# Two layers of cross-attention over 64 sequences: a third of the q and k restack transfers issued by ScalarE

### What does this kernel compute?

```python
# first layer
h = layer_norm(x, ln1_g, ln1_b)
x = x + mha(h, h, h, sa_wq, sa_wk, sa_wv, sa_wo, causal=True)
h = layer_norm(x, ln2_g, ln2_b)
x = x + mha(h, encoder_output, encoder_output, ca_wq, ca_wk, ca_wv, ca_wo, causal=False)
h = layer_norm(x, ln3_g, ln3_b)
x = x + (relu(h @ ffn_w1 + ffn_b1) @ ffn_w2 + ffn_b2)
# second layer
xq, ctx = layer_norm(x, qn_w, qn_b), layer_norm(context, cn_w, cn_b)
q, (k, v) = heads(xq @ q_w), heads(ctx @ kv_w)
attn = softmax(where(xa_mask, -max, q @ k.T * D ** -0.5))
x = x + (attn @ v) @ proj_w + proj_b
h = layer_norm(x, n2_w, n2_b)
x = x + gelu(h @ fc1_w + fc1_b) @ fc2_w + fc2_b
```

### What was edited?

The second copy of `q_hi` (block 2 of `qs`) and the two halves of the second copy of `k_hi` (block 1 of `ks`) are issued by ScalarE, right after it has evicted that part, instead of by SyncE. SyncE keeps two transfers for q and four for k. The bytes, the waits of TensorE and everything else stay as they were.

```diff
+        def key_rows(v, a, c, e, part):
+
+            n, row = keys_of(a), 32 * c + DK * e
+            src = part[P // 2 * e:P // 2 * (e + 1), 0:KT * n].rearrange("p (k n) -> p k n", k=KT)
+            return v.ks[row:row + DK, :, e, 0:n].bitcast(F32), src.bitcast(F32)
...
                 elif what[0] == "split" and what[1] == "q":
 
-                    for c, part in ((0, v.q_hi), (2, v.q_hi), (1, v.q_lo)):
-                        signal = v.lo_ready if part is v.q_lo else v.f_ready
-                        if c != 2:
-                            sp.wait_ge(signal.sem, signal.value(seq, what[1:]))
-                        sp.dma_start(v.qs[32 * c:32 * c + 32, :, :].bitcast(F32), part.bitcast(F32))\
-                            .then_inc(v.q_loaded.sem, 16)
+                    sp.wait_ge(v.f_ready.sem, v.f_ready.value(seq, what[1:]))
+                    sp.dma_start(v.qs[0:32, :, :].bitcast(F32), v.q_hi.bitcast(F32)).then_inc(v.q_loaded.sem, 16)
+                    sp.wait_ge(v.lo_ready.sem, v.lo_ready.value(seq, what[1:]))
+                    sp.dma_start(v.qs[32:64, :, :].bitcast(F32), v.q_lo.bitcast(F32)).then_inc(v.q_loaded.sem, 16)
                 elif what[0] == "split" and what[1] == "k":
-                    n = keys_of(what[2])
-                    for c, part in ((0, v.k_hi), (1, v.k_hi), (2, v.k_lo)):
+                    for c, part in ((0, v.k_hi), (2, v.k_lo)):
                         signal = v.lo_ready if part is v.k_lo else v.f_ready
-                        if c != 1:
-                            sp.wait_ge(signal.sem, signal.value(seq, what[1:]))
+                        sp.wait_ge(signal.sem, signal.value(seq, what[1:]))
                         for e in range(2):
...
                     act.activation(hi, bank_of(v, what)[:, 0:width], ACT.Copy).then_inc(v.f_ready.sem, 1)
+                    if what[0] == "q":
+                        act.wait_ge(v.f_ready.sem, v.f_ready.value(seq, what))
+                        act.dma_start(v.qs[64:96, :, :].bitcast(F32), v.q_hi.bitcast(F32)).then_inc(v.q_loaded.sem, 16)
+                    elif what[0] == "k":
+                        act.wait_ge(v.f_ready.sem, v.f_ready.value(seq, what))
+                        for e in range(2):
+                            dst, src = key_rows(v, what[1], 1, e, v.k_hi)
+                            act.dma_start(dst, src).then_inc(v.k_loaded.sem, 16)
```

More of the change, by code:

```diff
@@ L472, in step @@
                 elif what[0] == "split" and what[1] == "q":
-                    for c, part in ((0, v.q_hi), (2, v.q_hi), (1, v.q_lo)):
-                        signal = v.lo_ready if part is v.q_lo else v.f_ready
-                        if c != 2:
-                            sp.wait_ge(signal.sem, signal.value(seq, what[1:]))
-                        sp.dma_start(v.qs[32 * c:32 * c + 32, :, :].bitcast(F32), part.bitcast(F32))\
-                            .then_inc(v.q_loaded.sem, 16)
+                    sp.wait_ge(v.f_ready.sem, v.f_ready.value(seq, what[1:]))
+                    sp.dma_start(v.qs[0:32, :, :].bitcast(F32), v.q_hi.bitcast(F32)).then_inc(v.q_loaded.sem, 16)
+                    sp.wait_ge(v.lo_ready.sem, v.lo_ready.value(seq, what[1:]))
+                    sp.dma_start(v.qs[32:64, :, :].bitcast(F32), v.q_lo.bitcast(F32)).then_inc(v.q_loaded.sem, 16)
                 elif what[0] == "split" and what[1] == "k":
-                    n = keys_of(what[2])
-                    for c, part in ((0, v.k_hi), (1, v.k_hi), (2, v.k_lo)):
+                    for c, part in ((0, v.k_hi), (2, v.k_lo)):
                         signal = v.lo_ready if part is v.k_lo else v.f_ready
-                        if c != 1:
-                            sp.wait_ge(signal.sem, signal.value(seq, what[1:]))
+                        sp.wait_ge(signal.sem, signal.value(seq, what[1:]))
                         for e in range(2):
[L487 to L491, removed]
+                            dst, src = key_rows(v, what[2], c, e, part)
+                            sp.dma_start(dst, src).then_inc(v.k_loaded.sem, 16)
                 elif what[0] == "c":
```

### Where does the old version spend its time?

The page is one execution under the profiler, slowest core; times in us unless marked ns, Lnnn a source line. Parts: engine busy times, 40 slices in busy tenths (PEclk is TensorE's granted clock), DMA queues, the critical chain, the costliest instruction groups (busy, mean ns, idle before and its releaser), DMA issues. The chain is left out here.

```text
span 7170.1 us, 137970 instructions
## 1 busy us (share of the span) xinstructions
PE 5680.4 (79%) x43904; PEld 4988.6 (70%) x43904; DVE 3995.0 (56%) x9425; ACT 2534.0 (35%) x4992; POOL 1199.3 (17%) x1484
## 2 busy tenths in 40 slices
PE   5878877878887887788788785788878787878787
PEld 4767767766766766676676674677777777777777
DVE  5555555555555555555555554555555555555555
ACT  2333333333333333333333332333333333333333
POOL 0111111111111111111111111222222222222222
PEclk8888888888988888888898887888898888888888
DMA  3333333233333333323323332222222222222221
GB/s 62 54 55 54 48 57 56 44 57 56 50 51 56 54 48 56 56 44 56 56 46 54 56 46 49 45 41 41 41 42 46 46 41 41 41 41 46 47 41 32
DMA packets 369593, 351.06 MB, mean 49 GB/s; under 512 B 155696, under 2 KB 294352, under 8 KB 369104
## 3 DMA queue, kind: packets, MB, share of 16 engines
q1 hardware_dynamic: 369104, 344.41, 29.6%
HBM read 59.00 MB, written 33.55 MB: 13 GB/s over the span
## 5 line engine op out<-in xcount | busy, mean ns | idle before, releaser
L728 DVE TENSOR_REDUCE L_neg<-L_ring 128x4 f32<-128x480 f32 (+2 forms) x1792 | 1132.0, 669 | 1149.4 <-PE L_ring L868 638.3
L601 ACT ACTIVATE L_probs<-L_ring 120x512 f32<-120x512 f32 (+1 forms) x1792 | 965.8, 598 | 1047.2 <-PE L_ring L903 894.4
L868 PE MATMUL L_ring<-L_ks,L_qs 96*128 96x240 f32 x2048 | 549.6, 386 | 871.8 <-DMA L_qs<-L_probs 629.0
L868 PEld LDWEIGHTS L_ring<-L_ks,L_qs 96*128 96x128 f32 x2048 | 443.7, 280 | 915.8 <-issue 872.8
L528 POOL TENSOR_TENSOR L_rstd<-L_rstd,L_minus_half 128x2 f32<-128x2 f32 (+1 forms) x384 | 279.0, 727 | 4139.9 <-DVE L_rstd L683 4139.9
L790 PE MATMUL L_ring<-L_ht_hi,L_w_hi 128*128 128x256 f32 x2048 | 614.9, 300 | 115.7 <-DVE L_ht_lo L712 115.7
L581 ACT ACTIVATE L_split<-L_ring,L_b 128x256 f32<-128x256 f32 x1024 | 429.4, 470 | 757.0 <-PE L_ring L790 748.2
L790 PE MATMUL L_acc<-L_w_hi,L_big_hi 128*128 128x256 f32 x2048 | 627.7, 307 | 49.5 <-DVE L_big_lo L712 49.4
L903 PE MATMUL L_ring<-L_qs,L_ks 98*120 98x256 f32 (+1 forms) x3072 | 622.8, 302 | 8.3 <-DMA L_qs<-L_c 8.3
L790 PE MATMUL L_acc<-L_w_hi,L_big_lo 128*128 128x256 f32 x2048 | 603.1, 295 | 0.0
L790 PE MATMUL L_acc<-L_w_lo,L_big_hi 128*128 128x256 f32 x2048 | 602.6, 294 | 0.0
(11 more groups left out here) (155 smaller groups left out, 13708.9 us busy)
## 6 DMA issues: line engine op xcount, KB each, us to landing
L_qs<-L_probs SPq DMA_DIRECT2D x576, 256.0 KB, 6.8
L_ks<-L_probs SPq DMA_DIRECT2D x384, 128.0 KB, 7.3
L_ks<-L_probs SPq DMA_DIRECT2D x768, 60.0 KB, 2.6
L_xin<-in_x SPq DMA_DIRECT2D x64, 256.0 KB, 2.8
middle<-L_x SPq DMA_DIRECT2D x64, 256.0 KB, 7.0
L_xin<-middle SPq DMA_DIRECT2D x64, 256.0 KB, 5.7
out<-L_x SPq DMA_DIRECT2D x64, 256.0 KB, 6.2
L_cin<-in_ctx SPq DMA_DIRECT2D x128, 120.0 KB, 2.7
```

The source lines that it names most:

```text
L601: act.activation(probs_of(v, (a, g))[0:rows, 512 * n:512 * n + 512], bank_of(v, (*what, n))[0:rows, :], ACT.Exp, scale=DK ** -0.5).then_in ...
L728: dve.tensor_reduce(out, scores, AX.X, ALU.max, negate=True).then_inc(v.maxed.sem, 1)
L868: last = pe.matmul(halves[u], qs[:, n, u * P:(u + 1) * P], ks[:, n, :, 0:CTX], start=u == 0, stop=not masked and u == 1)
```

### How fast was the old version?

| what | value |
|---|---|
| three runs, us | 7164.69, 7162.09, 7144.86 (median 7162.09) |
| span of the profiled execution, us | 7170.1 |
| PE busy | 5680.4 us, 79% |
| VectorE (DVE) busy | 3995.0 us, 56% |
| ScalarE (ACT) busy | 2534.0 us, 35% |
| mean granted TensorE clock | 0.880 |
| transfers `L_qs<-L_probs` | 576 of 256 KB, all issued by SyncE (SPq) |
| transfers `L_ks<-L_probs` | 384 of 128 KB and 768 of 60 KB, all issued by SyncE |
| PE `L_ring` L868 waiting for `L_qs<-L_probs` | 629.0 us in 127 waits |
| PE `L_ring` L874 waiting for `L_qs<-L_probs` | 161.9 us in 33 waits |

### Faster or slower?

The edit cost 1.8% of the run time.

The kernel became slower: 7281.91 us median (7269.23 to 7288.4, four runs) against 7160.71 us (the kernel before with a fourth run), a ratio of 1.0177 (95% interval 1.016 to 1.0194). The profiled execution has a span of 7286.6 us.

What follows compares the result with a forecast made beforehand. It took TensorE to wait for restacked q and k, bounded by full DMA engines near 130 GB/s. Second layer 1.3 - 0.65 = +0.65 us for 64 sequences, about +42 us, first layer 0: 7200 us, range 7020 to 7250.

Steps and rivals of the forecast that it cites:

- the direction: Whole kernel: slower by over 0.3% was the likeliest outcome, chance 0.42, with 7200 us predicted.
- this mechanism: Second layer: two k issues ahead of ScalarE's heads eviction push it, the q product and q_hi back by about 1.3 us.
- The strongest rival of the prediction: Both layers' restack: two queues beat 130 GB/s, saving about 1.7 and 0.6 us a sequence; faster by over 0.3%, chance 0.38.
- the size in the second layer: Second layer: net +0.65 us for each of 64 sequences, about +42 us.
- Both terms: Second layer, each sequence: about 1.3 us lost by two ScalarE issues, 0.65 us saved as q skips SyncE's sixth k issue.
- nothing lost in the first layer: First layer: change of 0 us expected.
- The first of these reasons: First layer restack: at an unchanged rate, 127 GB/s with full DMA engines, the same bytes end at the same time.
- The second reason: First layer: TensorE does not hang on ScalarE as in the second layer, so 0 us expected.

### Why was the prediction wrong?

**The cause.** The kernel is 121 us slower, by the profiles 71.3 us of it in the second layer and 46.1 in the first, because ScalarE issues two k transfers right after it evicts k, ahead of its next eviction. In the second layer that is the eviction of another sequence's heads, and TensorE's fixed order has the transposes of these heads ahead of the q product. Its wait for the heads grew from 78.7 to 171.4 us over the run. With ScalarE held up by two idle evictions instead, and no transfer moved, the second layer lost 82.9 us; with the change it lost 71.3. With the same transfers issued by the same engines, but the k issues put off until after the next eviction, the kernel took 7050.73 us: the change turned from 1.8% slower to 1.4% faster than before by the order of ScalarE's work alone. For the second layer each step of the chain is measured; the first layer's loss goes away by the same order, but its chain is known only in part.

**Right: the direction, and this mechanism.** The prediction forecast slower as likeliest, by the heads eviction being pushed back in the second layer. It also said that the transfers would take no less time on two queues. That holds in the second layer: the traces, averaged over 58 to 60 sequences of the second layer, give 8.33 us from SyncE's first q issue to the first maximum before and 8.33 us after, and 8.31 to 8.34 us in the four runs that moved parts of the transfers or only held up ScalarE. The Trainium skill ("DMA: Bandwidth & Descriptors", section "Issuing engines are not separate DMA queues") says that transfers from different engines run on the same 16 DMA engines, and that more issuers save only issue time; the trace agrees for the second layer, with the 8.33 us of both kernels. The strongest rival of the prediction, faster data on two queues with 7060 us, did not come.

**Wrong: the size in the second layer.** The sum was 1.3 us for two issues less 0.65 us saved at SyncE, +0.65 us a sequence or +42 us. Both terms were off. By the same averages, with the time counted from the start of the k eviction:

| mean, us | before | after | after, k issues put off |
|---|---|---|---|
| heads eviction starts | 0.27 | 1.75 | 0.27 |
| q_hi eviction starts | 3.50 | 5.43 | 3.10 |
| first q issue by SyncE | 4.56 | 6.05 | 3.72 |
| first maximum starts | 12.90 | 14.38 | 12.05 |
| next k eviction, from that maximum | 30.16 | 29.81 | 28.89 |

The heads slipped by 1.48 us, not 1.3: the two issues took 1.23 us, but they started only when the k eviction had ended, where the heads eviction had followed 0.27 us after its start. q_hi slipped by 1.93 us, more than the heads. SyncE, with two k issues fewer, gave back 1.06 - 0.62 = 0.44 us, the time from the start of the q_hi eviction to the first q issue, not 0.65. So the first maximum came 1.48 us later; 0.35 us came back afterwards. That leaves 1.13 us a sequence, and 61 sequences make 69 of the measured 71.3 us. q_hi slipped further than the heads since TensorE's clock fell during the longer wait in most sequences: in 49 of 61 it came more than 3.2 us after the heads, against 19 before and none with the k issues put off. Timeline and windows of such a sequence after the change:

```profile
6023.03 0.60 ACT L598 ACTIVATE L_heads<-L_acc 128x512 f32<-128x512 f32 x1 [1.38 <-issue]
6023.75 1.11 PE L938 MATMUL L_ring<-L_ident,L_heads 128*128 128x128 f32 x4 [2.52 <-ACT L_heads L598]
...
6027.46 0.60 ACT L547 ACTIVATE L_probs<-L_ring 128x512 fp32r<-128x512 f32 x1 [3.84 <-PE L_ring L781]
```

```profile
6022.00:6023.00 1.00, 0.00 (x0) 0.00 (x0) 0.09 (x1) 0.00 (x0) 0.00 (x0) 0.98 0.04 12
6023.00:6024.00 1.00, 0.25 (x1) 0.25 (x2) 0.00 (x0) 0.60 (x1) 0.00 (x0) 0.50 0.67 193
6024.00:6025.00 1.00, 1.00 (x6) 1.00 (x6) 0.10 (x1) 0.00 (x0) 0.00 (x0) 0.50 0.55 102
6025.00:6026.00 1.00, 1.00 (x7) 1.00 (x6) 0.65 (x3) 0.00 (x0) 0.00 (x0) 0.50 0.22 62
```

The clock falls while TensorE stands idle. The q product follows at a granted clock of 0.50, which is 1.2 GHz, with 6 or 7 matmuls a microsecond. q_hi is evicted 4.43 us after the heads; in another sequence after the change (5979.60 to 5982.43), which had as long a wait, 2.51 us, but kept 2.4 GHz, it was 2.83 us.

**Wrong: nothing lost in the first layer.** The prediction set 0 there, since the same bytes at the same rate end at the same time and TensorE does not wait for ScalarE. The first layer lost 46.1 us. The first of these reasons failed: the bytes did not end at the same time. The last landing of self-attention's q came 20.5 us after the first q issue of cross-attention before, and 21.3 us after, averaged over 61 sequences, with the same 2.64 MB moved in between. The second reason held: TensorE's wait for the heads in this layer was 12.1 us before and 12.2 after. But its waits at the maxima, which need these transfers, grew (us in total, times, longest; first before, then after; L868 and L859 are maxima of cross-attention, L874 and L865 of self-attention):

```profile
PE L_ring L868 <- DMA L_qs<-L_probs: 295.2, 61, 6.3
PE L_ring L868 <- issue: 241.9, 30, 8.5
PE L_ring L874 <- DMA L_qs<-L_probs: 141.8, 31, 5.2
```

```profile
PE L_ring L859 <- DMA L_qs<-L_probs: 343.7, 61, 6.8
PE L_ring L859 <- issue: 259.8, 30, 10.0
PE L_ring L865 <- DMA L_qs<-L_probs: 113.9, 31, 4.2
```

The waits for q went from 437.0 to 457.6 us. The wait for "issue", for which the trace shows no releaser, comes once in a turn of the loop, which runs two sequences; it went from 241.9 to 259.8 us. The matmuls were busy for 7.9 us more. That makes up the 46 us.

This loss too hangs on where the k issues stand. Put off in both attentions, the waits for q were 436.7 us and the wait once in a turn 238.2 us, and the layer was no slower than before. Put off in self-attention alone they were 433.8 and 263.9 us, so the wait for q was back; put off in cross-attention alone 447.3 and 234.6 us, so the wait in the turn was back. The layer then lost 11.3 or 5.9 us. Where only k or only q moved, it lost 0.6 us or gained 21.6, so by these profiles neither makes the loss alone. The stretch of 21.3 us above was 20.7 us with self-attention's k put off and 21.2 with cross-attention's, so the later landing does not explain the loss alone either.

The trace shows the loss in some turns only. In the kernel before, the two sequences of nearly every turn took 64.9 and 68.2 us from load to load; after, about two in five took near 66.2 and 70.4. In the longer sequences of the first kind the matmuls were busy for 55.1 us on average against 53.2 in the others, at a mean granted clock of 0.89 against 0.92; in those of the second kind the wait in the turn was 9.8 us against 8.0. These are windows of the kernel after, two of a sequence of 64.8 us and then three of one of 66.0 us, from the time when the first self-attention maximum starts:

```profile
2084.00:2087.00 3.00, 3.00 (x10) 2.62 (x11) 2.00 (x4) 0.00 (x0) 0.00 (x0) 0.50 0.01 3
2087.00:2090.00 3.00, 3.00 (x17) 2.26 (x16) 3.00 (x6) 0.43 (x1) 0.00 (x0) 0.94 0.02 5
```

```profile
2220.00:2223.00 3.00, 3.00 (x13) 2.26 (x11) 3.00 (x6) 0.00 (x0) 0.00 (x0) 0.58 0.02 5
2223.00:2227.00 4.00, 4.00 (x17) 3.61 (x16) 2.83 (x6) 1.08 (x2) 0.00 (x0) 0.50 0.01 2
2227.00:2230.00 3.00, 3.00 (x28) 2.11 (x31) 2.03 (x3) 1.49 (x3) 0.00 (x0) 0.94 0.00 0
```

In the first the clock is up again after some 3 us, in the second after some 7 us.

One thing goes with the later landing in the kernel before, the kernel after and all six runs. Where a packet of q8, a queue that loads instructions, moved during cross-attention's q restack, the first maximum started at least 10.3 us after the q_hi eviction, and elsewhere at most 9.3 us after it. With the change this befell 31 of 61 sequences, before 3. It does not make the loss by itself, as with ScalarE held up by idle evictions it befell 31 too, and that layer lost nothing. Why it takes the k issues of both attentions to bring the longer turns stays open.

### What carries over to other kernels?

Moving a transfer's issue to another engine is a choice of a place in that engine's order. Each issue here held ScalarE for about 0.6 us although the data flowed elsewhere, so look at what the engine does next and who waits for it. Put the issue behind that work, if the transfer itself has time to spare. Price a delay by the whole chain behind it: where it lengthens an idle stretch of TensorE, the products that follow may run at half the clock.

### What did the runs show of the hardware that was not expected?

- ScalarE held TensorE's chain up as much by issuing as by working: two issues of 0.62 us (median of 384) and two idle evictions of 512 columns moved the heads eviction by 1.48 and 1.39 us, and cost the second layer 81.7 us (with only the k transfers moved) and 82.9 us.
- One packet of an instruction queue (323 packets, 5.29 MB over the run, some 16 KB each) among the q transfers of the first layer went with a first maximum of cross-attention that came over 1 us later, in every one of 150 such restacks in eight kernels; none of the 338 others was as late.
- 0.84 us less from the k eviction to the first q issue, a sequence, shortened the second layer by 123.4 us over 61 sequences, 2.0 us each, in one profiled execution of either kernel. In the part of the sequence after the first maximum, the matmuls were busy for 26.41 us on average instead of 27.63, as the mean granted clock rose from 0.88 to 0.94.
